# Token LayerNorm, token rounding and the context split moved to other bodies and steps of a software-pipelined attention kernel

**Profile.** The page is one execution under the profiler, slowest core; times in us unless marked ns, Lnnn a source line. Parts: engine busy times, 40 slices in busy tenths (PEclk is TensorE's granted clock), DMA queues, the critical chain, the costliest instruction groups (busy, mean ns, idle before and its releaser), DMA issues. The chain is left out here.

```text
span 3546.1 us, 82210 instructions
## 1 busy us (share of the span) xinstructions
PE 2875.2 (81%) x27075; PEld 2105.8 (59%) x27075; DVE 2904.3 (82%) x7496; ACT 2316.7 (65%) x6360; POOL 1309.1 (37%) x1435
## 2 busy tenths in 40 slices
PE   0488879787888878787888879787888879988687
PEld 0356656565666656565666656565666656666455
DVE  6588898888978988888879888889879898887533
ACT  0366767677757767676757767576757777777232
POOL 2133443344433443344433443344434443444211
PEclk9899999999999999999999999999999999999899
DMA  5000000000000000000000000000000000000612
GB/s 203 31 9 18 17 27 28 18 18 27 21 25 17 17 27 27 18 18 27 20 25 17 17 27 28 18 18 27 21 25 17 17 27 16 18 20 19 193 60 81
DMA packets 83403, 115.50 MB, mean 33 GB/s; under 512 B 7328, under 2 KB 67616, under 8 KB 82208
## 3 DMA queue, kind: packets, MB, share of 16 engines
q1 hardware_dynamic: 81440, 105.86, 9.4%
q0 software_dynamic: 1536, 4.20, 0.4%
HBM read 83.54 MB, written 26.49 MB: 31 GB/s over the span
## 5 line engine op out<-in xcount | busy, mean ns | idle before, releaser
L1149 POOL TENSOR_TENSOR p_lo<-p_f,p_hi 128x512 f16<-128x512 f32 x448 | 539.4, 1204 | 1607.0 <-ACT p_hi L762 1606.9
L653 PE MATMUL o_ps<-v_hi,p_hi 128*128 128x129 f16 (+1 forms) x3840 | 719.7, 224 | 109.5 <-DVE p_lo L992 80.7
L655 PE MATMUL o_ps<-v_hi,p_lo 128*128 128x129 f16 (+1 forms) x3840 | 717.1, 224 | 0.0
L654 PE MATMUL o_ps<-v_lo,p_hi 128*128 128x128 f16 (+1 forms) x3840 | 716.3, 223 | 0.0
L706 ACT ACTIVATE raw_k<-work 128x256 f32<-128x256 f32 (+1 forms) x448 | 165.0, 368 | 672.9 <-PE work L563 672.0
L761 ACT ACTIVATE p_f<-score 128x512 f32<-128x512 f32 (+1 forms) x960 | 577.0, 601 | 25.7 <-PE score L634 18.0
L762 ACT ACTIVATE p_hi<-score 128x512 f16<-128x512 f32 (+1 forms) x960 | 583.1, 607 | 0.0
L563 PE MATMUL work<-wkv_hi,ctx_hi 128*128 128x256 f16 (+1 forms) x1664 | 467.0, 281 | 113.0 <-DVE selfT_lo L901 67.0
L914 DVE TENSOR_REDUCE mx<-work 128x1 f32<-128x834 f32 x512 | 510.2, 1016 | 14.9 <-PE work L583 13.7
L992 DVE TENSOR_TENSOR p_lo<-p_f,p_hi 128x512 f16<-128x512 f32 (+1 forms) x512 | 476.0, 930 | 45.6 <-ACT p_hi L762 34.8
L653 PEld LDWEIGHTS o_ps<-v_hi,p_hi 128*128 128x128 f16 (+1 forms) x3840 | 382.5, 100 | 171.8 <-DVE p_lo L992 91.5
(11 more groups left out here) (260 smaller groups left out, 6768.0 us busy)
## 6 DMA issues: line engine op xcount, KB each, us to landing
smooth<-inv_smooth SPq DMA_DIRECT2D x64, 256.0 KB, 3.4
piece<-in_w_experts SPq DMA_DIRECT2D x64, 216.0 KB, 3.1
w_split<-piece_hi SPq DMA_DIRECT2D x64, 108.0 KB, 2.8
w_split<-piece_lo SPq DMA_DIRECT2D x64, 108.0 KB, 3.0
ctx_in<-in_ctxT SPq DMA_DIRECT2D x8, 833.0 KB, 4.6
w_stage<-in_w_self SPq DMA_DIRECT2D x8, 768.0 KB, 6.5
ctx_in<-in_ctxT SPq DMA_DIRECT2D x8, 768.0 KB, 4.8
ew_hi<-w_split SPq DMA_DIRECT2D x1, 6048.0 KB, 24.6
```

Source lines behind the costliest of these rows:

```text
L653: nc.tensor.matmul(o, ph, v_hi[0:r, ap, k, :], start=first and j in (0, 3), stop=False, skip_group_check=True)
L654: nc.tensor.matmul(o[:, 0:D], ph, v_lo[0:r, ap, k, :], start=False, stop=False, skip_group_check=True)
L655: last = nc.tensor.matmul(o, pl, v_hi[0:r, ap, k, :], start=False, stop=final, skip_group_check=True)
L1149: nc.gpsimd.tensor_tensor(p_lo[0:r, m % RING, :], p_f[0:r, m % RING, :], p_hi[0:r, m % RING, :], ALU.subtract).then_inc(plo_pool, 1)
```

**Old kernel.**

| what | value |
|---|---|
| time, median of 3 | 3549.94 us (3545.43 to 3550.84) |
| the profiled execution's own time | 3548.13 us |
| span of its profile | 3546.1 us |
| mean granted TensorE clock | 0.961 |
| TensorE matmul busy | 2875.2 us (81%) |
| VectorE busy | 2904.3 us (82%) |
| ScalarE busy | 2316.7 us (65%) |
| GpSimd busy | 1309.1 us (37%) |
| DMA queues, share of 16 engines' span | 9.4% and less |

**Task.**

```python
x = x + tanh(g_xattn) * xattn(layernorm(x), ctx, ...)     # x (8,256,256), ctx (8,1601,256)
def xattn(hidden, cond, ...):
    ln_out = ln(hidden, ln_w, ln_b)                       # the second LayerNorm of the same tokens
    q, k, v, qx = (fp8_linear(ln_out, w, in_scale) for w, in_scale in ...)   # x / in_scale, clip, bf16, fp8
    kx, vx = split(cond @ w_kv_x.T)                       # 8 groups, head width 128
    core, xout = gqa(q, k, v), gqa(qx, kx, vx)            # per group: 2 query heads, 256 + 1601 keys
    return fp8_linear(concat(core, xout), wproj)
```

**Change tried.** The LayerNorms and the product with the input scales go from one part in each of the steps 5 to 14 of body 1 to one part in each of the steps 4, 6, 10 and 12 of bodies 1 to 3. Magnitudes of the first 128 tokens go to step 6 of body 4 and those of the second to step 6 of body 5 (both were in body 5, steps 7 and 10); GpSimd's sum and difference follow at steps 7 and 9 (were 8, 9, 11, 12 of body 5). The low halves of the context are made in two instructions each, at steps 10 and 12 of body 5 (was one at 13), and 6 and 10 of body 6 (was one at 6); the high half of the second part moves from step 4 to 2. Job XA1 moves from step 3 to 4 of body 6. In every body with outputs to round, GpSimd's difference of that rounding moves from step 6 to step 4. The remaining edits replace conditions and waits accordingly.

```diff
-ROUND_JOBS = {1: ["XA0"], 3: ["XA1"]}
+ROUND_JOBS = {1: ["XA0"], 4: ["XA1"]}
...
-        CTX_STEPS = {G - 3: (0, 9, 13), G - 2: (1, 4, 6)}
+        CTX_STEPS = {G - 3: (0, 9, (10, 12)), G - 2: (1, 2, (6, 10))}
+        TOKEN_BODIES, TOKEN_STEPS = (1, 2, 3), (4, 6, 10, 12)
+        MAG_BODIES, MAG_STEP, ROUND_STEPS = (4, 5), 6, (7, 9)
...
-        MAG_STEPS = (7, 10)
...
-                if not self.early() and st == 0:
+                if not self.early():
                     dve.wait_ge(ro_done, self.at)
...
-            def split_ctx(self, part):
+            def split_ctx(self, part, c):
                 c0, c1 = CTX_PARTS[part]
-                self.dve.wait_ge(ctx_hi_done, (self.b + 1) * len(CTX_PARTS) + (part + 1))
-                nc.vector.tensor_tensor(ctx_lo[:, :, c0:c1], ctx_in[:, :, 0:c1 - c0], ctx_hi[:, :, c0:c1], ALU.subtract)\
-                    .then_inc(ctx_split, 1)
+                if c == 0:
+                    self.dve.wait_ge(ctx_hi_done, (self.b + 1) * len(CTX_PARTS) + (part + 1))
+                last = nc.vector.tensor_tensor(ctx_lo[:, c, c0:c1], ctx_in[:, c, 0:c1 - c0], ctx_hi[:, c, c0:c1], ALU.subtract)
+                if c == CK - 1:
+                    last.then_inc(ctx_split, 1)
...
                     if k == 0 and attend and ot:
-                        if proj and g == G - 2:
-                            self.dve.wait_ge(rq_done, (b + 1) * ST + ST)
+                        if self.more and g - 1 in MAG_BODIES:
+                            self.dve.wait_ge(rq_done, (b + 1) * ST + (MAG_BODIES.index(g - 1) + 1))
                         self.round_outputs(self.at - 1)
...
-                    if attend and k >= 5:
-                        next(tokens, None)
-                    if attend and phase_a and k in MAG_STEPS:
-                        self.token_magnitudes(MAG_STEPS.index(k))
-                    if attend and proj and g in CTX_STEPS and k == CTX_STEPS[g][2] and (phase_a or g == G - 2):
-                        self.split_ctx(CTX_STEPS[g][0])
+                    if attend and g in TOKEN_BODIES and k in TOKEN_STEPS:
+                        next(self.tokens, None)
+                    if attend and self.more and g in MAG_BODIES and k == MAG_STEP:
+                        self.token_magnitudes(MAG_BODIES.index(g))
+                    if attend and self.more and g in CTX_STEPS and k in CTX_STEPS[g][2]:
+                        self.split_ctx(CTX_STEPS[g][0], CTX_STEPS[g][2].index(k))
...
-        ROUND_STEPS = {8: (0,), 9: (1,), 11: (2,), 12: (3,)}
...
-                    if attend and ot and k == 6:
+                    if attend and ot and k == 4:
                         self.round_difference(ro[:], self.at - 1, ro_sum, ro_done)
...
-                    if attend and phase_a and k in ROUND_STEPS:
-                        for n in ROUND_STEPS[k]:
-                            self.round_tokens(n // 2, n % 2)
+                    if attend and self.more and g in MAG_BODIES and k in ROUND_STEPS:
+                        self.round_tokens(MAG_BODIES.index(g), ROUND_STEPS.index(k))
```

More of the change, by code:

```diff
@@ L143, in rest @@
         for g in range(1, G):
-            proj, prep, phase_a = not (last and g >= G - 2), not (last and g == G - 1), not last and g == G - 3
-            engine.body(b, g, Jobs(half, n), prep=prep, proj=proj, phase_a=phase_a)
+            proj, prep = not (last and g >= G - 2), not (last and g == G - 1)
+            engine.body(b, g, Jobs(half, n), prep=prep, proj=proj)
             n += len(sum(body_jobs(True, prep, proj, True, proj and g == G - 2, False), []))
@@ L514, in index @@
                 self.row = b + 1 if g >= G - 2 else b
+                self.more = not (isinstance(b, int) and b == B - 1)
             def kv_home(self, j):
@@ L784, in body @@
                         self.scale_self(*SCALE_STEPS[k])
-                    if attend and proj and g in CTX_STEPS and k == CTX_STEPS[g][1] and (phase_a or g == G - 2):
+                    if attend and self.more and g in CTX_STEPS and k == CTX_STEPS[g][1]:
                         self.split_ctx(CTX_STEPS[g][0])
@@ L1032, in body @@
                 first = phase_a and not attend
-                normed = first or (g == 1 and not (isinstance(b, int) and b == B - 1))
-                tokens = self.norm_tokens() if normed else iter(())
+                if first or g == TOKEN_BODIES[0]:
+                    self.tokens = self.norm_tokens() if self.more else iter(())
                 steps = body_jobs(attend, prep, proj, ot, proj and g == G - 2, pj)
                 if first:
-                    for _ in tokens:
+                    for _ in self.tokens:
                         pass
@@ L1041, in body @@
                     for part in range(len(CTX_PARTS)):
-                        self.split_ctx(part)
+                        for c in range(CK):
+                            self.split_ctx(part, c)
                 for k, names in enumerate(steps):
                     if k == 0 and attend and ot:
-                        if proj and g == G - 2:
-                            self.dve.wait_ge(rq_done, (b + 1) * ST + ST)
+                        if self.more and g - 1 in MAG_BODIES:
+                            self.dve.wait_ge(rq_done, (b + 1) * ST + (MAG_BODIES.index(g - 1) + 1))
                         self.round_outputs(self.at - 1)
@@ L1064, in body @@
                                 break
-                    if attend and k >= 5:
-                        next(tokens, None)
-                    if attend and phase_a and k in MAG_STEPS:
-                        self.token_magnitudes(MAG_STEPS.index(k))
-                    if attend and proj and g in CTX_STEPS and k == CTX_STEPS[g][2] and (phase_a or g == G - 2):
-                        self.split_ctx(CTX_STEPS[g][0])
+                    if attend and g in TOKEN_BODIES and k in TOKEN_STEPS:
[4 more added lines that the diff above has]
+                        self.split_ctx(CTX_STEPS[g][0], CTX_STEPS[g][2].index(k))
                 if attend:
-                    assert next(tokens, None) is None
+                    if g == TOKEN_BODIES[-1]:
+                        assert next(self.tokens, None) is None
                     self.take_outputs(1, g)
```

**Effect.** New time over old: 1.0197, so slower.

The changed kernel took 3620.72 us (median of 3, 3620.44 to 3623.21) against 3549.94 us: a ratio of 1.0197, 95% interval 1.0181 to 1.0212, so 71 us slower. The forecast was 3605 us in a range of 3500 to 3665, slower with a chance of 0.69.

The account below looks back on a forecast made before the run. VectorE and TensorE were taken to pace each other in turn in bodies without added row work. 3550 plus 127 less 67 made 3610 us, taken as 3605 for some absorption; the range was 3500 to 3665.

Parts of the forecast that it names:

- The price of a body: At step 4, GpSimd's difference holds VectorE's rstd chain and the v_lo behind it; nearly every body grows by 2.05 us.
- The price of the move: Over 62 bodies, the difference at step 4 delays TensorE's token projection by 2.05 us each, making 127 us.
- a little: Bodies that carry row work may absorb a little of the growth, so 3605 us was taken in place of 3610.
- 67 us saved by the spread of LayerNorm, rounding and context: Row work spread over more bodies hides partly in VectorE's idle time; about 67 us saved over seven rows.
- The LayerNorm's part: VectorE's 13.1 extra us of body 1, spread over three bodies: a good third hides, 5.5 us a row.
- The rest: Rounding and context, spread likewise, should give back some 4 us a row and part of the clock.
- The rival: TensorE's later idle time in the body absorbs most of the 2.05 us; spread alone shows, 3483 us; faster given 0.26.

**Why the prediction was right, and where its terms were off.**

The main cause of the slowdown is the one forecast. GpSimd's difference of the output rounding (2.13 us) was moved to step 4 of every body, onto VectorE's chain of small operations on the keys' variance. One of them then took 2.05 us in place of 0.17, the chain and the v_lo behind it (the low half of the values, which VectorE makes) came later, and TensorE waited 2.23 us in place of 0.35 for the work slot that this v_lo frees. The move alone, in the kernel before, made it 142 us slower (3691.85 against 3550.30 us); taking it back in the changed kernel gave 103 us (3517.72 against 3620.72). That it is the overlap with the chain, and not the lateness of what GpSimd does behind it, was shown by holding the difference until the chain was done, ahead of the same scaling of keys: 3565.76 us, 15 us more than before. Half the difference at that place gave half the hold (1.09 us) and 41 us.

**The price of a body.** It was put at 2.05 us, the time for which the difference holds the chain. The wait grew by 1.88 us, and the shorter bodies of the last row, which has no row work, by 1.86 us (43.84 to 45.70): the term was right for these. What it left out is the clock. In many bodies, behind the same 2.23 us wait, TensorE runs at the lower level for a stretch (mean granted clock 0.62 over 4 us, against 1.00, in the kernel with only the difference moved), and the body is 1.4 us longer still: 47.13 of the last row, 47.3 elsewhere. In the changed kernel that held for every body 7 and for three of five plain bodies of the last row. Which bodies fall is not settled; the wait is the same in both. With the difference in halves and a wait of 1.25 us no plain body had the second length.

**The price of the move, 2.05 us in each of 62 bodies, 127 us.** The move alone cost 142 us, from a larger price in many plain bodies and a smaller one in body 1 (61.5 to 61.1 us), where the difference at step 6 had held an operation of the LayerNorm: TensorE's wait behind that fell from 4.54 us to 2.24 us in the body looked at. In the changed kernel the move cost only 103 us: bodies 2 to 5 together grew by 3.0 us a row when the difference was put at step 4 on top of the spread, against 10.7 us without the spread. The prediction allowed "a little" (5 us) for bodies with row work; it was 39 us. The reason shows in TensorE's later waits. In one body 4 they were these, with the spread alone and then in the changed kernel (those at the body's start and end are the same in both):

```profile
2349.59 0.28 PE L553 MATMUL work<-w_self,xq_hi 128*128 128x260 f16 x1 [0.34 <-DVE v_lo L894]
...
2360.12 0.53 PE L586 MATMUL work<-kxT_hi,selfT_hi 128*128 128x417 f16 x2 [1.24 <-DVE v_lo L894]
...
2368.55 0.23 PE L656 MATMUL o_ps<-v_hi,p_hi 128*128 128x129 f16 x1 [2.68 <-DVE p_lo L994]
```

```profile
2420.15 0.29 PE L553 MATMUL work<-w_self,xq_hi 128*128 128x260 f16 x1 [2.23 <-DVE v_lo L894]
...
2437.26 0.23 PE L656 MATMUL o_ps<-v_hi,p_hi 128*128 128x129 f16 x1 [2.21 <-DVE p_lo L994]
```

The row work that was spread makes TensorE wait for VectorE later in the body anyway, and a TensorE that comes 1.88 us late waits less there: the wait of 1.24 us is gone, the one of 2.68 us became 2.21 us, and this body took 47.4 and 47.5 us. Over bodies 2 to 5 together the wait before the token projection grew by 7.5 us a row, and TensorE's other waits shrank by 4.8 us (means over the seven rows, added up from TensorE's timelines), 34 us in all; in body 7, without row work, the others are 4.2 us in both kernels. What these bodies still grew by is in part the clock: bodies 4 with the same waits took 47.5, 48.9 or 50.5 us.

**67 us saved by the spread of LayerNorm, rounding and context.** This is the step that failed. The spread saved 33 us (3550.30 less 3517.72). The LayerNorm's part was near: 44 us alone against 5.5 us a row, 38.5 us. The rest was to give 4 us a row and part of the clock, and cost 12 us in all (44 less 33). The reason lies in one number of the diff that the prediction did not follow: the second piece of the low context stands at step 10 of body 6, one step ahead of the projection that reads it, where it was done at step 6 before. TensorE waited 3.5 us there, 24.7 us over seven rows. With the piece at step 7 the kernel with the spread took 3472.73 us, 45 us less: 36 us of them in body 6, the wait and a higher clock behind it, and 6 us in body 4, where the edit changes nothing. With the piece sooner the spread saves 77 us (3550.11 less 3472.73), and what is not LayerNorm gives 33 of them (77 less 44), against the forecast 4 us a row, 28 us: the forecast was near for the idea and not for the change as made.

The terms as measured: 142 for the difference, less 77 for the spread, plus 45 for the late piece, less 39 for what the two together cost less than apart (142 less 103), make the 71 us. The last term is what is left over, so the sum must come out; the 34 us of later waits are the part of it that the traces show. The forecast 127 less 67, less 5, made 55. The direction was right on the mechanism. That the size was near is partly luck: the missed cost of the late piece and the missed overlap cancel (45 against 39).

**The rival,** that TensorE's later idle time would absorb the wait, falls as the account of the whole, and holds in part. In a body without row work the idle time that is left (0.65, 1.4, 0.7 and 1.2 us, in this order) is the same before and after, and the body grew by the whole wait. In bodies 2 to 5 the later waits took up 4.8 of 7.5 us a row.

**What to carry to other kernels.**

Before a GpSimd operation on SBUF is moved "to where GpSimd is idle", look at what VectorE does in that stretch: in this kernel a GpSimd operation that started between two operations of a chain held the next one until it ended, and an operation of 2.1 us moved by two steps cost 142 us. Behind the chain's semaphore the same operation cost 0.8 us in a body without row work and 15 us in all. What a wait costs also depends on what waits come behind it: where TensorE waits for VectorE again later, part of it comes back. And when work is spread over more steps, check the last piece against its first reader, not the first piece.

**What the runs showed of the hardware.**

- A VectorE operation on seven elements a lane that takes 0.17 us took 2.05 us beside a GpSimd operation of 2.13 us and 1.09 us beside one of 1.16 us. VectorE's p_lo, with two SBUF inputs, took 1.80 us beside GpSimd's scaling of keys in the changed kernel and 0.69 us with no GpSimd operation beside it. A reduction that reads PSUM was not held beside GpSimd's p_lo (1.02 us).
- The same wait of 2.23 us on TensorE was followed in some bodies by a granted clock of 1.00 and in others by 0.62 over the next 4 us, with nothing different in the 12 us of rows ahead of it: 45.9 or 47.3 us. Of TensorE's clock, the Trainium skill, page "TensorE: Matmul & The Clock Gate", section "Part 1: The HAM clock gate (the "warmup" mystery)", says that there are only the two levels. The trace is in line with that: the token projection's matmuls of 260 columns start 0.21 us apart in such a stretch of the changed kernel and 0.11 us apart in the kernel before.
